# Attention row transfers merged, the rows of the maxima issued from ScalarE, and 14 blank matmuls

**Profiler page.** The page is one execution under the profiler, slowest core; times in us unless marked ns, Lnnn a source line. Parts: engine busy times, 40 slices in busy tenths (PEclk is TensorE's granted clock), DMA queues, the critical chain, the costliest instruction groups (busy, mean ns, idle before and its releaser), DMA issues. The chain is left out here.

```text
span 705.6 us, 14396 instructions
## 1 busy us (share of the span) xinstructions
PE 488.4 (69%) x5143; PEld 313.0 (44%) x5143; DVE 396.9 (56%) x856; ACT 297.6 (42%) x519; POOL 292.1 (41%) x398
## 2 busy tenths in 40 slices
PE   5789987988987978989215101399598988988100
PEld 2334443444443434445213000299487877777100
DVE  3655675667675665557662000177377776777156
ACT  1154565566565565462152000177253533534015
POOL 4211243234333142132527777200026666567456
PEclk9985798699798696686656555599799999999755
DMA  2211233343333234211401111000561111001094
GB/s 74 79 49 42 62 91 107 90 109 93 107 92 107 86 105 112 82 44 43 122 12 52 51 53 53 23 2 3 142 169 34 32 37 33 30 30 33 10 236 122
DMA packets 72393, 50.31 MB, mean 71 GB/s; under 512 B 9450, under 2 KB 64884, under 8 KB 72324
## 3 DMA queue, kind: packets, MB, share of 16 engines
q1 hardware_dynamic: 67780, 40.92, 21.1%
q0 software_dynamic: 4544, 8.47, 3.7%
HBM read 24.96 MB, written 22.95 MB: 68 GB/s over the span
## 5 line engine op out<-in xcount | busy, mean ns | idle before, releaser
L454 DVE TENSOR_REDUCE row_max<-s_ps 128x2 f32<-128x512 f32 x256 | 165.5, 685 | 107.8 <-PE s_ps L571 106.8
L359 ACT ACTIVATE probs<-ring_ps 128x1024 f32<-128x1024 f32 x128 | 130.9, 1023 | 111.5 <-PE ring_ps L587 111.4
L1380 POOL DMA_INDIRECT results<-gated,dest x78 | 93.4, 1198 | 123.7 <-DVE gated L1481 103.4
L571 PE MATMUL s_ps<-k_stack,q_stack 24*128 24x256 f16 x512 | 94.4, 308 | 36.1 <-DMA q_stack<-max_t 33.1
L1452 ACT ACTIVATE hid_r<-h_ps_r,bias 128x256 f32<-128x256 f32 x156 | 61.2, 475 | 91.1 <-PE h_ps_r L977 49.9
L587 PE MATMUL ring_ps<-q_stack,k_stack 26*128 26x256 f16 x512 | 96.3, 314 | 2.3 <-DMA q_stack<-max_t 2.3
L605 PE MATMUL av_ps<-probs,v_aug 128*32 128x256 f32 x1024 | 88.4, 475 | 0.0
L571 PEld LDWEIGHTS s_ps<-k_stack,q_stack 24*128 24x128 f16 x512 | 39.8, 101 | 102.3 <-DMA q_stack<-max_t 42.2
L961 POOL DMA_INDIRECT slots<-rows,slot_at x64 | 62.5, 977 | 32.5 <-issue 18.9
L989 PE MATMUL y_ps_r<-w,hid_r 128*128 x312 | 60.2, 221 | 3.7 <-issue 3.4
L988 PE MATMUL y_ps_r<-w,hid_r 128*128 x312 | 59.3, 220 | 2.9 <-issue 2.8
(11 more groups left out here) (172 smaller groups left out, 1044.9 us busy)
## 6 DMA issues: line engine op xcount, KB each, us to landing
slots<-empty_row SPq DMA_DIRECT2D x6, 780.0 KB, 5.9
expert<-results SPq DMA_DIRECT2D x16, 256.0 KB, 5.1
w_or_slots<-slots SPq DMA_DIRECT2D x3, 1040.0 KB, 11.2
q_stack<-q_rows SPq DMA_DIRECT2D x64, 48.0 KB
k_stack<-k_rows SPq DMA_DIRECT2D x64, 48.0 KB
w_or_slots<-in_w_fc SPq DMA_DIRECT2D x9, 256.0 KB, 2.8
w_or_slots<-in_w_proj SPq DMA_DIRECT2D x9, 256.0 KB, 3.3
x_t<-in_x_t SPq DMA_DIRECT2D x16, 128.0 KB, 2.3
```

Of the source, the lines that this page charges most:

```text
L359: nc.scalar.activation(probs[:, n % PROBS], ring(key), ACT.Exp, scale=SCORE_SCALE).then_inc(ring_emptied, 1)
L454: nc.vector.tensor_reduce(row_max[:, h], s1_ps[:, h % 2], AX_X, ALU.max, negate=True).then_inc(max_done, 1)
L571: mm = nc.tensor.matmul(s1_ps[:, h % 2, t], band_of(q_stack, b, h, TERM_ROWS)[:, t * P:(t + 1) * P], band_of(k_stack, b, h, TERM_ROWS), st ...
L1380: nc.gpsimd.indirect_dma_start(out=a["results"][:, :], out_offset=bass.IndirectOffsetOnAxis(ap=dest[:, t.buf, half:half + 1], axis=0), in_ ...
```

**Starting point.**

| | us |
|---|---|
| Time, median of 3 runs (lowest, highest) | 707.73 (707.36, 708.46) |
| The profiled execution's own time, and its span | 707.38, 705.6 |
| TensorE busy in the span (matmuls) | 488.4 |
| VectorE, ScalarE, GpSimd busy | 396.9, 297.6, 292.1 |
| TensorE, ScalarE busy from 150 to 180 us (granted clock 0.98) | 25.19, 19.68 |
| Second-half rows of the maxima first issued, two steps at full clock | 152.21, 167.74 |
| The same, two steps at the low clock | 57.56, 80.61 |
| Shifted scores of the first batch start, after an idle time of TensorE | 33.54, 2.98 |

**Task.**

```python
# x: 16 batches x 256 tokens x 128; 16 heads of 8
q = (x @ Wq.T + bq).reshape(b, s, 16, 8)
k = (x @ Wk.T + bk).reshape(b, s, 16, 8)
v = (x @ Wv.T + bv).reshape(b, s, 16, 8)
attn = softmax(einsum('bqhd,bkhd->bhqk', q, k) / sqrt(8)) * head_mask[None, :, None, None]
x = layernorm(x + einsum('bhqk,bkhd->bqhd', attn, v).reshape(b, s, 128) @ Wo.T + bo)
# then: x = layernorm(x + shared expert(x) + the two routed experts of 8, by gate)
```

**Change tried.** Rows of q and of k now lie in one DRAM tensor and one stack, so that a transfer of each pair does what two did. The four transfers of a half of the maxima become two, and ScalarE issues them right behind its evacuation, instead of SyncE in its own order. GpSimd adds the bias at the end of a step instead of ahead of the splits. Ahead of the first shifted scores of the first batch stand 14 matmuls of zeros into a free ring buffer. No computed value changes.

```diff
-        q_rows = nc.dram_tensor("q_rows", [2, TERM_ROWS, HEADS, SEQ], F16, kind="Internal").ap()
-        k_rows = nc.dram_tensor("k_rows", [2, TERM_ROWS, HEADS, SEQ], F16, kind="Internal").ap()
+        qk_rows = nc.dram_tensor("qk_rows", [2, 2 * TERMS, DH, HEADS, SEQ], F16, kind="Internal").ap()
...
-        q_stack = sb("q_stack", [P, 2, IN_BAND, SEQ], F16)
-        k_stack = sb("k_stack", [P, 2, IN_BAND, SEQ], F16)
+        qk_stack = sb("qk_stack", [P, 2, 2, IN_BAND, SEQ], F16)
+        q_stack, k_stack = qk_stack[:, :, 0], qk_stack[:, :, 1]
...
 @block.sync
-            def load_max(b, half):
-                sp.wait_ge(max_evacuated, 2 * b.n + half + 1)
-                rows = IN_BAND * TILES
-                for part in range(MAX_PARTS):
-                    for k in range(BANDS // 2):
-                        row = (half * (BANDS // 2) + k) * BAND + TERM_ROWS + part
-                        of = (part * (BANDS // 2) + k) * rows
-                        sp.dma_start(q_stack[row:row + 1, b.par].rearrange("o g (t q) -> o (g t) q", t=TILES),
-                                     max_t[of:of + rows, half, :]).then_inc(max_in[half], 16)
...
-                    sp.dma_start(q_stack[rows, b.par], q_rows[b.par, :, heads]).then_inc(stacks_in[b.par][half], 16)
-                    sp.dma_start(k_stack[rows, b.par], k_rows[b.par, :, heads]).then_inc(stacks_in[b.par][half], 16)
+                    sp.dma_start(qk_stack[rows, b.par], terms[:, :, heads]).then_inc(stacks_in[b.par][half], 16)
...
-                sp.dma_start(q_to[:, 0:1], q_part[:, 0:1]).then_inc(rows_out[b.par], 16)
-                sp.dma_start(k_to[:, 2:3], k_part[:, 0:1]).then_inc(rows_out[b.par], 16)
+                sp.dma_start(rows[:, 0:2 * TERMS:2 * TERMS - 1], parts[:, :, 0]).then_inc(rows_out[b.par], 16)
                 sp.wait_ge(qk_split, 2 * b.n + 2)
-                sp.dma_start(q_to[:, 1:3], q_part[:, 0:2]).then_inc(rows_out[b.par], 16)
-                sp.dma_start(k_to[:, 0:2], k_part[:, 0:2]).then_inc(rows_out[b.par], 16)
+                sp.dma_start(rows[:, 1:2 * TERMS - 1], parts.rearrange("p s i t -> p (s i) t")).then_inc(rows_out[b.par], 16)
...
             def step(t):
-                if late.exists():
-                    load_max(late, 1)
...
-                if now.exists():
-                    load_max(now, 0)
...
 @block.gpsimd
-                if last.exists():
-                    add_bias(last)
                 if now.exists():
                     split_max(now, 0)
                 if ahead.exists():
                     split_qk(ahead)
+                if last.exists():
+                    add_bias(last)
...
 @block.scalar
+            def load_max(b, half):
+                act.wait_ge(max_evacuated, 2 * b.n + half + 1)
+                rows = BANDS // 2 * IN_BAND * TILES
+                for part in range(MAX_PARTS):
+                    row = half * (BANDS // 2) * BAND + TERM_ROWS + part
+                    act.dma_start(q_stack[row:row + BAND + 1:BAND, b.par].rearrange("k g (t q) -> k (g t) q", t=TILES),
+                                 max_t[part * rows:(part + 1) * rows, half, :]).then_inc(max_in[half], 16)
...
                     evacuate_max(late, 1)
+                    load_max(late, 1)
...
                     evacuate_max(now, 0)
+                    load_max(now, 0)
...
 @block.tensor
             def wait_for_shifted(b, n):
+                if b.n == 0 and n == 0:
+                    keep_clock(14)
                 if n % HALF == 0:
-                    pe.wait_ge(max_in[n // HALF], 64 * (b.n + 1))
+                    pe.wait_ge(max_in[n // HALF], 32 * (b.n + 1))
```

More of the change, by code:

```diff
@@ L226, in load_stacks @@
                     sp.wait_ge(ring_filled, filled(("pair", b.n - 2, (half + 1) * PAIRS // 2 - 1)))
+                terms = qk_rows[b.par].rearrange("(i r) d h t -> (r d) i h t", i=2)
                 for band in range(half * (BANDS // 2), (half + 1) * (BANDS // 2)):
@@ L229, in load_stacks @@
                     heads = slice(band * IN_BAND, (band + 1) * IN_BAND)
-                    sp.dma_start(q_stack[rows, b.par], q_rows[b.par, :, heads]).then_inc(stacks_in[b.par][half], 16)
-                    sp.dma_start(k_stack[rows, b.par], k_rows[b.par, :, heads]).then_inc(stacks_in[b.par][half], 16)
+                    sp.dma_start(qk_stack[rows, b.par], terms[:, :, heads]).then_inc(stacks_in[b.par][half], 16)
             def send_rows(b):
-                q_to = q_rows[b.par].rearrange("(r d) h t -> (d h) r t", r=TERMS)
-                k_to = k_rows[b.par].rearrange("(r d) h t -> (d h) r t", r=TERMS)
-                q_part, k_part = qk_parts[:, b.par, 0], qk_parts[:, b.par, 1]
+                parts, rows = qk_parts[:, b.par], qk_rows[b.par].rearrange("s d h t -> (d h) s t")
                 if b.n >= 2:
                     for half in range(2):
-                        sp.wait_ge(stacks_in[b.par][half], 64 * b.half)
+                        sp.wait_ge(stacks_in[b.par][half], 32 * b.half)
                 sp.wait_ge(qk_split, 2 * b.n + 1)
-                sp.dma_start(q_to[:, 0:1], q_part[:, 0:1]).then_inc(rows_out[b.par], 16)
-                sp.dma_start(k_to[:, 2:3], k_part[:, 0:1]).then_inc(rows_out[b.par], 16)
+                sp.dma_start(rows[:, 0:2 * TERMS:2 * TERMS - 1], parts[:, :, 0]).then_inc(rows_out[b.par], 16)
                 sp.wait_ge(qk_split, 2 * b.n + 2)
-                sp.dma_start(q_to[:, 1:3], q_part[:, 0:2]).then_inc(rows_out[b.par], 16)
-                sp.dma_start(k_to[:, 0:2], k_part[:, 0:2]).then_inc(rows_out[b.par], 16)
+                sp.dma_start(rows[:, 1:2 * TERMS - 1], parts.rearrange("p s i t -> p (s i) t")).then_inc(rows_out[b.par], 16)
             send_rows(Batch(0))
@@ L261, in step @@
                 if new.exists():
-                    sp.wait_ge(rows_out[new.par], 64 * (new.half + 1))
+                    sp.wait_ge(rows_out[new.par], 32 * (new.half + 1))
                     load_stacks(new, 0)
-                if now.exists():
-                    load_max(now, 0)
                 if ahead.exists():
@@ L304, in split_qk @@
                 if b.n >= 2:
-                    pool.wait_ge(rows_out[b.par], 64 * b.half)
+                    pool.wait_ge(rows_out[b.par], 32 * b.half)
                 nc.gpsimd.tensor_scalar(parts[:, :, 0], qk[:], 1.0, 1.0, ALU.mult, ALU.mult).then_inc(qk_split, 1)
@@ L363, in evacuate_max @@
                 if b.n >= 1:
-                    act.wait_ge(max_in[half], 64 * b.n)
+                    act.wait_ge(max_in[half], 32 * b.n)
                 nc.scalar.activation(max_t[:, half], turned_max, ACT.Copy).then_inc(max_evacuated, 1)
+            def load_max(b, half):
[5 more added lines that the diff above has]
+                                 max_t[part * rows:(part + 1) * rows, half, :]).then_inc(max_in[half], 16)
             def evacuate(which, b, bias):
@@ L436, in _ @@
             nc.vector.memset(blank[:], 0.0).then_inc(blank_made, 1)
-            nc.vector.memset(k_stack[:], MAX_UNIT).then_inc(k_cleared, 1)
+            nc.vector.memset(k_stack, MAX_UNIT).then_inc(k_cleared, 1)
             nc.vector.memset(v_aug[:], 0.0).then_inc(bv_made, 1)
@@ L564, in wait_for_scores @@
                 if h % HALF == 0:
-                    pe.wait_ge(stacks_in[b.par][h // HALF], 64 * (b.half + 1))
+                    pe.wait_ge(stacks_in[b.par][h // HALF], 32 * (b.half + 1))
                 if b.n >= 1 or h >= 2:
```

**Estimate beforehand.** TensorE was taken to set attention's pace, waiting nearly always for the maxima's rows. Some 12 us from steps at the low clock plus 14 us from the clock made 26 us saved, giving 682 us, range 660 to 703.

**Effect.** The kernel now needs 7.2% less time.

The kernel after takes 654.7 us (median; 649.92 to 659.0) against 708.09 us before in the same comparison (700.39 to 715.02): ratio 0.9277, 95% interval 0.9228 to 0.9325. The profiled execution after took 652.4 us, its span is 650.6 us.

What follows compares the result with a forecast made beforehand.

Steps and rivals of the forecast that it cites:

- That two issues for four would remove most of the waiting: In attention, two issues save about 1.35 us per wait for the maxima's rows, so about 25 of 33.1 us can go.
- That ScalarE, held by its issues, would let the gain go in steps at full clock: In attention, issues take 43 us of ScalarE's time; full-clock steps gain nothing, leaving some 12 us from low-clock steps.
- That leaving SyncE's order would help: In attention, ScalarE sends the maxima's transfers free of SyncE's order and row transfers; no separate size given.
- The clock, counted as two slow steps spared, 14 us: In attention, fewer long waits spare about two low-clock steps of 23 us in place of 15.5, 14 us.
- That the 14 blank matmuls fill the first long wait: In attention, blank matmuls fill the first of the waits behind the clock's slow steps; no separate size given.
- The merged rows of q and k and GpSimd's new order: In attention, part of TensorE's 2.5 us wait for GpSimd's split goes, as the bias add no longer stands ahead.
- The strongest rival: In attention, ScalarE issues above 0.68 us delay exponentials, stalling TensorE 0.5 us a step: 8 us, 716 us; slower 0.09.

**Why the prediction was wrong.**

The main cause of the outcome is the merging of the maxima's transfers from four to two. With that one edit in the kernel before, still issued by SyncE, it took 650.35 us against 703.25 us (ratio 0.934; the whole change 0.9277). With all else of the change in place and SyncE as the issuer, four transfers took 676.09 us (ratio 0.9705) and two 633.95 us (0.8962). Four issues on SyncE took 2.70 us, two take 1.05 us; the 1.65 us saved are more than the 1.38 us that TensorE waited on average.

- **That two issues for four would remove most of the waiting: right.** The waits for the maxima's rows fell from 33.1 us to 1.9 us, and with the merging alone to 13.5 us.
- **That ScalarE, held by its issues, would let the gain go in steps at full clock: wrong, and the step that failed first.** A step at full clock fell from 15.53 to 14.27 us, which over 16 steps would be 20 us; the forecast counted 12 us, from steps at the low clock alone, and gave no working for them. It took the 1.25 us of idle time ahead of one exponential for all that ScalarE had to spare. The table of the kernel before has ScalarE busy 19.68 of 30 us at that clock, so it idled 10.3 us, some 5.3 us a step, against the 2.7 us a step that its issues were to take. The cost itself is real: ScalarE computed nothing for 1.20 us at a pair of issues, and TensorE waited 12.2 us for its results.
- **That leaving SyncE's order would help: not in the change as it was made.** With the maxima merged and nothing else changed, TensorE waited 13.5 us for their rows with SyncE issuing and 4.2 us with ScalarE, but then also 7.9 us for exponentials; the kernel took 650.35 and 649.76 us (ratios 0.934 and 0.9222, intervals that overlap). With the rest of the change in place, SyncE issued 0.02 us after the evacuation, a step took 13.61 us and the kernel 633.95 us, 3% less than with ScalarE as the issuer (ratios 0.8962 and 0.9277): there the move gave time back. The Trainium skill says on its page "DMA: Bandwidth & Descriptors" (section "Issuing engines are not separate DMA queues") that starting DMAs on several engines at once saves only the time it takes to initiate them. The runs fit that, as an issue took 0.51 us on SyncE and 0.52 us on ScalarE (medians), and they add that on ScalarE this time was taken from a chain that TensorE waits for.
- **The clock, counted as two slow steps spared, 14 us: right in mechanism, half the size.** By the mean grants (0.80 over 292 us, 0.93 over 240 us) attention spent 117 us at the low clock before and 34 us after. A step took 23.05 us at the low clock and 15.53 us at full clock, so a microsecond of low clock costs 1 - 15.53 / 23.05 = 0.33 us, and 83 us fewer are worth 27 us by that estimate. With 27 and 20 us, 47 of the 52 us by which attention became shorter are found. With the 20 us alone put right the forecast would have been 674 us, with the 27 us alone 669 us, with both 661 us. That the clock is a cause and not only a follower was shown by filling the waits of the kernel before with blank matmuls and changing no transfer: the grant rose from 0.80 to 0.99 and the kernel took 676.93 us against 706.95 us.
- **That the 14 blank matmuls fill the first long wait: they did, and it was worth nothing.** They were sized by the wait of the kernel before, 2.98 us; with the faster path 0.79 us of it is left. They kept the grant at 1.00 where it was 0.50 without them (32 to 34 us), but held the first shifted scores back by 2.4 us. The kernel after without them took 647.17 us (ratio 0.9152, with them 0.9277).
- **The merged rows of q and k and GpSimd's new order** had only part of a 2.5 us wait in the sum. Together with the blanks, and with the maxima's path left as it was, they took the kernel to 676.09 us (ratio 0.9705). They also ended the long waits that were left with the merging alone (13.5 us against 4.9 us, SyncE issuing). Which of them does it was not tried alone.

The strongest rival was that issues on ScalarE stall the ring of scores by 0.5 us a step net. Projections did wait for exponentials, 7.9 us in 13 waits of up to 0.9 us, but the shorter path outweighed it.

**What to carry to other kernels.**

Where the pacing engine waits for a row of small transfers, count the issues that stand in line ahead of the last one: halving them here took 1.65 us off a path that was waited on twice a step, and 7% off the kernel. Moving the two that were left to ScalarE gave nothing clear by itself, and lost 3% with the rows of q and k merged and the other edits in place. Leave the issuing to the engine that computes nothing if it is there in time; on a busy engine every issue stands in its own chain. A wait of TensorE is priced at its own length and at the low clock that follows it, and filling it with blank matmuls is an experiment that tells the two apart.

**What the runs showed of the hardware that was not expected.**

Low clock lasted far longer than the wait that came before it. In the kernel before, four windows behind the short stretch at 48 to 52 us (TensorE busy 1.46 of 4 us):

```profile
60.00:64.00 4.00, 4.00 (x23) 2.25 (x22) 2.05 (x5) 1.50 (x2) 0.85 (x2) 0.50 0.35 106
64.00:68.00 4.00, 4.00 (x38) 1.63 (x40) 2.51 (x5) 1.99 (x2) 2.21 (x5) 0.50 0.05 16
68.00:72.00 4.00, 4.00 (x25) 1.83 (x19) 1.29 (x2) 1.73 (x4) 0.00 (x0) 0.50 0.03 8
72.00:76.00 4.00, 4.00 (x34) 1.71 (x31) 1.99 (x4) 1.27 (x2) 0.63 (x3) 0.50 0.45 129
```

The grant stayed at 0.50 although the records (in which the ends of matmuls are modelled) show TensorE busy throughout. Waits of about 1 us, as at 156.04 us in that kernel, came and went at 1.00.

A merged transfer also issues faster than one of the four it replaces, with twice the rows. Issues on SyncE with the merging alone, then in the kernel before (ns, shortest, median and longest; first and last start):

```profile
L218 SPq DMA_DIRECT2D q_stack<-max_t x64: 495/506/1226, 27.4 to 264.1; - x64
```

```profile
L220 SPq DMA_DIRECT2D q_stack<-max_t x128: 634/635/1380, 28.0 to 315.5; - x128
```
